# Low parts of the latent keys made by GpSimd beside other groups of expert chunks

## The chip, the cores and the metric

The kernel runs on one core of a Trainium2 chip. The metric is the device time of one execution in microseconds (us), from the first to the last instruction and what lies around them; the time of a kernel is the median of its runs.

## What is computed

Two layers of a transformer, each of cross attention and a mixture of experts, on `x` of 2 x 1024 tokens and 256 features; every part adds to `x`. Two of the four parts bear on the change.

The first mixture of experts (8 experts, three layers of 256 x 256 with ReLU, the best two of eight by a gate), cut short:

```python
vals, idx = jax.lax.top_k(probs, 2)
h = relu(einsum('bsd,edo->ebso', x, w1) + b1)
h = relu(einsum('ebso,eop->ebsp', h, w2) + b2)
y = relu(einsum('ebso,eop->ebsp', h, w3) + b3)
v = einsum('ebso,bse->eo', y, w_tok)     # one vector per expert
out = einsum('bse,eo->bso', ind, v)
```

The second attention, whose queries and keys pass through latents of 96 and 64 numbers, in 16 heads against 77 keys:

```python
kv_c, qc = kv @ w_kv_comp, q @ w_q_down
scores = (q_nope . k_nope + q_rope . k_rope) * scale
out = softmax(masked scores) @ v @ w_out
```

## The kernel before

All engines have their own hand-written instruction streams, tied by semaphores; the order on each is the order in the code. The program goes through first attention, gate and routing, the first experts, second attention, and second experts.

**The first experts.** The routed tokens are laid into 39 chunks of 128 slots (`NCH`), each of one expert. They run in 13 groups of three chunks (`NSTR` = 3); `it` counts groups from 0 to 12, `s` the chunk in a group, and the text names groups by `it`. The loops are unrolled. In group `it`:

- GpSimd gathers the rows of the chunks with an indirect DMA each (L548) into `g0`, one buffer per `s`. The gather of a group waits until TensorE has transposed the rows of the group before it out of that buffer (L547). TensorE transposes one group ahead, so GpSimd's code for group `it` runs where TensorE passes from group `it` - 2 to group `it` - 1.
- TensorE (`chunks`, L1691 to L1698) does the first and second layers of the three chunks, 24 matmuls each (L1691), then the third layer (L1698) chunk by chunk with the transposes of the next group's rows between (L1679). The first layer of chunk `s` waits for the staged weights of that chunk and for VectorE to have taken the result of the same chunk of the group before out of PSUM (`l_sb`).
- ScalarE evicts with ReLU (L771), and copies the transposed rows (L766).
- VectorE (`chunks`) does, in this order: three register loads of the next experts' numbers (L1125); one part of the attention mask (L1151 to L1160, in groups 1 to 5); two low parts of `vw` (L1165, in groups 6 to 11); copies of biases and weights of the next group into `stage` (L1129, L1130), each of which waits for ScalarE's second layer of that chunk; then for each chunk the addition of the third bias (L1135, one input in PSUM; its semaphore is `l_sb`), ReLU and weight (L1139), and the sum into `vsum` (L1145), of which that of one chunk comes behind the bias of the next.

**Split constants.** The second attention multiplies in the format fp32r with a high and a low part of each operand. The latent keys `anope` (96 x 2464) are split in four parts of 616 columns (`ANC` = 4): ScalarE makes the high parts `an_hi` in groups 1 and 2 (L782, `HI_STEPS`), GpSimd the low parts `an_lo` = `anope` - `an_hi` (L552), one per group, behind the third gather of that group. TensorE waits for all four (`const_lo`) only when the experts are over, before the first scores. VectorE makes the low parts of `vw`.

```python
LO_STEPS = {it: (2 * it - 12, 2 * it - 11) for it in range(6, 12)}
pe.wait_ge(sC["const_lo"], ANC)
```

Of the kernel before, what the change touches and what calls it, by code (L numbers as in the profile page):

```python
# [28 lines left out]
NSTR = 3  # L29
# [43 lines left out]
def build(nc, io):  # L73
# [3 lines left out]
    ALU = mybir.AluOpType  # L77
# [3 lines left out]
    with ExitStack() as st:  # L81
        def sb(name, shape, dt=F32):
            return st.enter_context(nc.sbuf_tensor(name, shape, dt))

        def sem(name):
            return st.enter_context(nc.semaphore(name))
# [37 lines left out]
        anope = sb("anope", [DQ, B, H, LK])  # L124
# [36 lines left out]
        def sb(name, shape, dt=F32):  # L161
# [75 lines left out]
        an_hi = sb("an_hi", [DQ, B, H, LK], F32R)  # L237
# [37 lines left out]
        an_lo = sb("an_lo", [DQ, B, H, LK], F32R)  # L275
# [62 lines left out]
        sC = {n: sem("c_" + n) for n in (  # L338
            "const_hi const_lo vw_lo mask_ready lo_done qlo kvc_ps kvc_sb kn_ps kn_sb v_ps v_sb a_ps a_sb kr_ps kr_sb kr_mul vw_ps "
            "vw_sb zero rstd xn_ready xT_ps xT_sb qc_ps qc_sb rope_ps rot_ready s_ps mask_done max_done sub_done exp_done "  # L340
            "sum_done rsum_done norm_done pta_ps ptb_ps pta_ev ptb_ev out_ps x_ready stats").split()}
# [12 lines left out]
        def an_part(t, p):  # L354

            return t[:].rearrange("p b h k -> p (b h k)")[:, AW * p:AW * p + AW]
# [13 lines left out]
        ANC = 4  # L370
# [95 lines left out]
        def _(pool):  # L466
# [74 lines left out]
            for c in range(NCH):  # L541
                it, s = c // NSTR, c % NSTR
                if c == NSTR:
                    pool.wait_ge(sB["rowhot_used"], 4)
                    nc.gpsimd.memset(vsum[:], 0.0).then_inc(sB["vsum_zero"], 1)
                if it:
                    pool.wait_ge(sB["tp_ps"], NSTR * (it - 1) + s + 1)  # L547
                pool.indirect_dma_start(out=g0[:, s, :], out_offset=None, in_=io["xn_dram"],  # L548
                                        in_offset=bass.IndirectOffsetOnAxis(ap=tok_i[:, c:c + 1], axis=0)).then_inc(gathered[s], 16)
                if s == NSTR - 1 and 3 <= it < 3 + ANC:  # L550
                    pool.wait_ge(sC["const_hi"], it - 2)
                    nc.gpsimd.tensor_tensor(an_part(an_lo, it - 3), an_part(anope, it - 3), an_part(an_hi, it - 3), ALU.subtract).then_inc(sC["const_lo"], 1)  # L552
            def latents_lo(i, s):
                m = 2 * i + s
                wait(pool, sC["qc_sb"], m + 1)
                wait(pool, sC["s_ps"], 2 * m - 2)
                nc.gpsimd.tensor_tensor(qc_lo[:, s % 2, :], qc[:, s % 2, :], qc_hi[:, s % 2, :], ALU.subtract).then_inc(sC["qlo"], 1)
# [1403 lines left out]
```

## Time and profile before

| | us |
|---|---|
| median of 3 runs | 672.77 (672.08 to 674.91) |
| the profiled execution | 669.78 |
| its span, first to last instruction | 668.0 |
| TensorE busy | 627.5 (94%) |
| VectorE busy | 489.3 (73%) |
| ScalarE busy | 265.9 (40%) |
| GpSimd busy | 230.8 (35%) |

All times in the rows are from the start of the span of the profiled execution. PE is TensorE, DVE is VectorE, ACT is ScalarE, POOL is GpSimd. Idle time ahead of a row stands in brackets with what ended it. The matmuls of the experts' groups 1 to 11 begin at 209.6 us, and the last group's third layer ends at 317.

### The profile page before, as it was taken

Reading aid. Unit: us, or ns where it says so; the run is one execution under the profiler, and the core shown is the slowest. Engines: PE = TensorE matmul, PEld = TensorE weight load, DVE = VectorE, ACT = ScalarE, POOL = GpSimd, SP = SyncE. Lnnn points to the kernel's source line nnn. Section 1 sums busy time; section 2 is a strip of 40 time slices with the busy share of each in tenths; the row PEclk is TensorE's granted clock in tenths of the full one; section 3 lists DMA queues with packets and bytes.
Section 4 is the critical chain, followed back from the end, with each engine's and each line's share of the span. In section 5 each row is a group of like instructions: output and inputs, shape, how many; then the busy total and the mean of one; then the engine's idle time right before and its main releaser. Section 6 shows DMA issues by size and latency. Waiting matters only on the chain.

```text
span 668.0 us, 12929 instructions
## 1 busy us (share of the span) xinstructions
PE 627.5 (94%) x4480; PEld 570.5 (85%) x4480; DVE 489.3 (73%) x1254; ACT 265.9 (40%) x789; POOL 230.8 (35%) x286
## 2 busy tenths in 40 slices
PE   7599999999979989999889999999999987999996
PEld 6488888867869979999689999999999976888885
DVE  5867777764645987775567978877877865888885
ACT  1156565656325756655112323233232321332322
POOL 0531221233442553330134554445445451222211
PEclk9789999998689999999789999999999987999999
DMA  8990000040021111111400000000000000000000
GB/s 244 349 232 2 1 2 1 1 134 10 0 96 40 49 49 36 45 43 24 127 1 1 1 1 1 1 1 1 2 1 1 1 1 0 18 24 20 23 26 24
DMA packets 24245, 27.30 MB, mean 41 GB/s; under 512 B 4851, under 2 KB 22325, under 8 KB 23925
## 3 DMA queue, kind: packets, MB, share of 16 engines
q1 hardware_dynamic: 20197, 19.26, 9.6%
q0 software_dynamic: 1872, 5.11, 2.8%
q10 hardware_dynamic: 2112, 2.10, 1.0%
q8 instruction: 37, 0.61, 0.4%
q14 instruction: 27, 0.22, 0.1%
HBM read 22.27 MB, written 4.19 MB: 40 GB/s over the span
## 4 chain that ended last, share of the span: by engine, by line
PE 82%; DVE 8%; issue 4%; DMA 2%; POOL 2%; ACT 1%; DVEq 0%; SPq 0%; POOLq 0%; ACTq 0%
PE ps L1871 12%; PE ps L1801 10%; PE ps L1691 10%; PE ps L1779 9%; PE ps L1513 5%; PE ps L1788 4%; PE ps L1794 4%; PE ps L1698 4%; PE ps L1554 2%; PE ps L1471 2%; PE ps L1646 2%; PE ps L1503 2%; PE ps L1769 2%; DMA x<-in_x 1%; PE ps L1486 1%
## 5 line engine op out<-in xcount | busy, mean ns | idle before, releaser
L1801 PE MATMUL ps<-krbd,rot 128*128 128x154 f32 x512 | 79.2, 298 | 0.0
L1691 PE MATMUL ps<-work,b 128*128 128x128 f32 x624 | 75.0, 280 | 2.9 <-DVE work L1135 2.2
L1691 PEld LDWEIGHTS ps<-work,b 128*128 128x128 f32 x624 | 73.0, 196 | 4.0 <-issue 2.4
L1801 PEld LDWEIGHTS ps<-krbd,rot 128*128 128x128 f32 x512 | 72.5, 194 | 0.0
L548 POOL DMA_INDIRECT lg_all<-xn_dram,tok_i x39 | 39.4, 1009 | 72.4 <-PE ps L1679 56.7
L771 ACT ACTIVATE work<-ps,bst 128x128 f32<-128x128 f32 x156 | 48.7, 363 | 30.3 <-PE ps L1691 30.3
L582 POOL TENSOR_TENSOR pc<-pc,pmax 128x616 f32<-128x616 f32 x32 | 38.9, 1217 | 60.8 <-DVE pmax L1269 60.8
L578 POOL TENSOR_TENSOR pc<-pc,psm 128x616 f32<-128x616 f32 x32 | 39.9, 1245 | 43.5 <-DVE psm L1277 43.5
L1257 DVE TENSOR_TENSOR rot<-ps,trig 128x512 f32<-128x512 f32 x64 | 43.9, 686 | 7.9 <-PE ps L1788 7.6
L1779 PE MATMUL ps<-vw_hi,pcT_hi 128*128 128x256 f32 (+1 forms) x160 | 48.4, 303 | 0.0
L1779 PE MATMUL ps<-vw_hi,pcT_lo 128*128 128x256 f32 (+1 forms) x160 | 46.0, 287 | 0.0
L1779 PE MATMUL ps<-vw_lo,pcT_hi 128*128 128x256 f32 (+1 forms) x160 | 45.3, 283 | 0.0
L1871 PE MATMUL ps<-we_hi,xhi 128*128 128x512 f32 x128 | 43.6, 422 | 0.0
L834 ACT ACTIVATE pc<-pc 128x616 f32<-128x616 f32 x32 | 23.0, 717 | 49.7 <-POOL pc L582 49.7
L827 ACT ACTIVATE pcT_hi<-ps 128x384 fp32r<-128x384 f32 x32 | 15.6, 488 | 67.3 <-PE ps L1769 67.1
L1788 PE MATMUL ps<-qc,wr 96*128 96x128 f32 x256 | 41.0, 284 | 1.1 <-ACT qc_hi L816 1.1
L1871 PE MATMUL ps<-we_lo,xhi 128*128 128x512 f32 x128 | 40.6, 399 | 0.0
L1871 PE MATMUL ps<-we_hi,xlo 128*128 128x512 f32 x128 | 40.6, 399 | 0.0
L1698 PE MATMUL ps<-w,work 128*128 x156 | 39.8, 380 | 0.0
L1358 DVE SCALAR_TENSOR_TENSOR acc<-ps,gates,acc 128x256 f32<-128x256 f32 x80 | 38.3, 479 | 1.3
L1788 PEld LDWEIGHTS ps<-qc,wr 96*128 96x128 f32 x256 | 36.4, 200 | 1.7 <-issue 0.9
L610 POOL TENSOR_TENSOR xlo<-xnT,xhi 128x256 fp32r<-128x256 f32 x16 | 11.8, 735 | 75.1 <-ACT xhi L868 75.1
(267 smaller groups left out, 1607.3 us busy)
## 6 DMA issues: line engine op xcount, KB each, us to landing
w<-in_L_ffn_w SPq DMA_DIRECT2D x6, 1024.0 KB
x<-in_x ACTq DMA_DIRECT2D x4, 512.0 KB, 8.9
xn_dram<-xng SPq DMA_DIRECT2D x16, 128.0 KB, 1.8
we<-in_L_ffn_We SPq DMA_DIRECT2D x2, 1024.0 KB, 6.9
out<-y SPq DMA_DIRECT2D x16, 128.0 KB, 1.7
trig<-in_c_trig SPq DMA_DIRECT2D x1, 1024.0 KB, 10.1
b<-in_L_xattn_w_out SPq DMA_DIRECT2D x1, 1024.0 KB, 10.9
b<-in_L_ffn_b SPq DMA_DIRECT2D x1, 1024.0 KB, 4.7
```

Source lines behind the costliest of these rows:

```text
L548: pool.indirect_dma_start(out=g0[:, s, :], out_offset=None, in_=io["xn_dram"], in_offset=bass.IndirectOffsetOnAxis(ap=tok_i[:, c:c + 1], a ...
L578: nc.gpsimd.tensor_tensor(pc[:, c], pc[:, c], bcast(psm[:, c], 2, LK), ALU.mult).then_inc(sC["norm_done"], 1)
L582: nc.gpsimd.tensor_tensor(pc[:, c], pc[:, c], bcast(pmax[:, c], 2, LK), ALU.subtract).then_inc(sC["sub_done"], 1)
L771: last = nc.scalar.activation((h1, h2)[l][:, s, m], ps[:, 3 * l + s, P * m:P * m + P], ACT.Relu, bias=bst[:, s, l, m:m + 1])
L1257: nc.vector.tensor_tensor(rot[:, g], bcast(ROPE[g % 2].rearrange("p (h q) -> p h q", h=2), 1, 2), bcast(trig[:, :, bass.ds(P * j, P)], 2, ...
L1358: nc.vector.scalar_tensor_tensor(acc[:, u], ps[:, e // 2, D * (e % 2):D * (e % 2) + D], gates[:, u, e:e + 1], so_far, ALU.mult, ALU.add).t ...
L1691: last = nc.tensor.matmul(ps[:, 3 * l + s, P * m:P * m + P], stage[:, s, l, k, P * m:P * m + P], (hx, h1)[l][:, s, k, :], start=k == 0, st ...
L1698: last = nc.tensor.matmul(ps[:, s, D:2 * D], h2[:, s, m, :], w0[:, bass.ds(e, 1), HIDDEN, m, :].squeeze(1), start=m == 0, stop=m == DK - 1)
L1779: last = nc.tensor.matmul(ps[:, 7, 0:D], a[r, c, j, :], w[r, u, c, j, :], start=c == 0 and j == 0 and t == 0, stop=c == 1 and j == NJ - 1 ...
L1788: last = nc.tensor.matmul(ROPE[g % 2][:, P * q:P * q + P], wr[:, 2 * g + q, :], qc[:, v, :], start=True, stop=True)
L1801: last = nc.tensor.matmul(ps[:, g, 2 * LK * q:2 * LK * (q + 1)], rot[:, g, w, q, :], krbd[:, w, v].rearrange("p a k -> p (a k)"), start=Fa ...
L1871: last = nc.tensor.matmul(ps[:, g, :], a[:, u, k, :], by_k(w)[:, k, 2 * D * g:2 * D * g + 2 * D], start=t == 0, stop=t == len(terms) - 1)
```

## The change

The subtraction L552 stands in GpSimd's code of groups 6 to 9 in place of groups 3 to 6, three groups later; its parts, its operands, its semaphore and what waits for it are the same. No other line differs.

```diff
-                if s == NSTR - 1 and 3 <= it < 3 + ANC:
-                    pool.wait_ge(sC["const_hi"], it - 2)
-                    nc.gpsimd.tensor_tensor(an_part(an_lo, it - 3), an_part(anope, it - 3), an_part(an_hi, it - 3), ALU.subtract).then_inc(sC["const_lo"], 1)
+                if s == NSTR - 1 and 6 <= it < 6 + ANC:
+                    pool.wait_ge(sC["const_hi"], it - 5)
+                    nc.gpsimd.tensor_tensor(an_part(an_lo, it - 6), an_part(anope, it - 6), an_part(an_hi, it - 6), ALU.subtract).then_inc(sC["const_lo"], 1)
```

On GpSimd, in the first experts, the kernel before has this order; L548 is the gather of one chunk, three of them a group, `vsum` is the sum that is cleared behind group 0's gathers, and L552 the subtraction:

```order
L545 MEMSET vsum 128x2048
L548 DMA lg_all<-xn_dram,tok_i 128x256 x9
L552 TENSOR_TENSOR an_lo<-anope,an_hi 96x616
L548 DMA lg_all<-xn_dram,tok_i 128x256 x3
L552 TENSOR_TENSOR an_lo<-anope,an_hi 96x616
L548 DMA lg_all<-xn_dram,tok_i 128x256 x3
L552 TENSOR_TENSOR an_lo<-anope,an_hi 96x616
L548 DMA lg_all<-xn_dram,tok_i 128x256 x3
L552 TENSOR_TENSOR an_lo<-anope,an_hi 96x616
L548 DMA lg_all<-xn_dram,tok_i 128x256 x18
```

Nine gathers, those of groups 1 to 3, stand ahead of the first subtraction. The same place on GpSimd in the changed kernel:

```order
L545 MEMSET vsum 128x2048
L548 DMA lg_all<-xn_dram,tok_i 128x256 x18
L552 TENSOR_TENSOR an_lo<-anope,an_hi 96x616
L548 DMA lg_all<-xn_dram,tok_i 128x256 x3
L552 TENSOR_TENSOR an_lo<-anope,an_hi 96x616
L548 DMA lg_all<-xn_dram,tok_i 128x256 x3
L552 TENSOR_TENSOR an_lo<-anope,an_hi 96x616
L548 DMA lg_all<-xn_dram,tok_i 128x256 x3
L552 TENSOR_TENSOR an_lo<-anope,an_hi 96x616
L548 DMA lg_all<-xn_dram,tok_i 128x256 x9
```

Nine gathers moved from behind the four subtractions to ahead of them; the order on every other engine is that of before.

## Rows read from the trace of the kernel before

**Rows 1.** Stretches between starts of third layers: length, busy time (count) by engine, granted clock

```profile
core 0: us, PE busy (x) PEld busy (x) DVE busy (x) ACT busy (x) POOL busy (x), PEclk, DMA share, GB/s
...
227.10:236.06 8.96, 8.87 (x69) 8.23 (x68) 8.27 (x17) 6.24 (x18) 4.75 (x5) 1.00 0.18 50
236.06:244.97 8.91, 8.87 (x67) 8.00 (x65) 7.14 (x13) 5.20 (x16) 4.48 (x5) 1.00 0.15 45
244.97:257.09 12.12, 9.35 (x69) 8.57 (x69) 9.91 (x22) 4.89 (x15) 4.46 (x5) 1.00 0.12 32
...
sum 99.41, PE 96.51 PEld 90.39 DVE 79.62 ACT 61.29 POOL 37.56; mean PE 8.77 PEld 8.22 DVE 7.24 ACT 5.57 POOL 3.41
```

**Rows 2.** Timeline of TensorE: first and second layers (start us, us, engine, line)

```profile
218.33 5.52 PE L1691 MATMUL ps<-work,b 128*128 128x128 f32 x48
...
226.94 5.87 PE L1691 MATMUL ps<-work,b 128*128 128x128 f32 x48
...
235.90 5.82 PE L1691 MATMUL ps<-work,b 128*128 128x128 f32 x48
...
245.73 2.02 PE L1691 MATMUL ps<-work,b 128*128 128x128 f32 x16 [0.75 <-DVE work L1135]
249.20 1.13 PE L1691 MATMUL ps<-work,b 128*128 128x128 f32 x8 [1.45 <-DVE work L1135]
```

**Rows 3.** Timeline of GpSimd: three of the four subtractions, and a gather

```profile
220.22 1.50 POOL L552 TENSOR_TENSOR an_lo<-anope,an_hi 96x616 fp32r<-96x616 f32 x1
225.21 1.34 POOL L548 DMA_INDIRECT lg_all<-xn_dram,tok_i  x1 [3.48 <-PE ps L1679]
...
237.76 1.51 POOL L552 TENSOR_TENSOR an_lo<-anope,an_hi 96x616 fp32r<-96x616 f32 x1
...
246.66 1.50 POOL L552 TENSOR_TENSOR an_lo<-anope,an_hi 96x616 fp32r<-96x616 f32 x1
```

**Rows 4.** VectorE's lines L1145 and L1139: durations in ns, minimum/median/maximum

```profile
L1145 DVE TENSOR_TENSOR vsum<-vsum,work x39: 405/411/2246, 209.3 to 318.5; 128x256 f32 x39
...
L1139 DVE TENSOR_SCALAR work<-work,wslot x39: 336/343/2233, 208.5 to 318.0; 128x256 f32<-128x256 f32 x39
```

**Rows 5.** Timeline of VectorE beside the four subtractions, groups 1 to 5

```profile
216.77 0.42 DVE L1135 TENSOR_TENSOR work<-ps,b 128x256 f32<-128x256 f32 x1
...
219.78 2.25 DVE L1145 TENSOR_TENSOR vsum<-vsum,work 128x256 f32 x1
221.94 1.43 DVE L1154 TENSOR_TENSOR negm<-iok,seg 128x1232 f32<-128x1232 f32 x1
...
225.63 0.42 DVE L1135 TENSOR_TENSOR work<-ps,b 128x256 f32<-128x256 f32 x1
...
228.65 2.22 DVE L1145 TENSOR_TENSOR vsum<-vsum,work 128x256 f32 x1
...
234.89 0.41 DVE L1135 TENSOR_TENSOR work<-ps,b 128x256 f32<-128x256 f32 x1
...
237.20 2.23 DVE L1139 TENSOR_SCALAR work<-work,wslot 128x256 f32<-128x256 f32 x1
...
241.46 1.44 DVE L1158 TENSOR_TENSOR negm<-negm,below 128x1232 f32<-128x1232 f32 x1 [1.47 <-issue]
...
246.28 2.18 DVE L1145 TENSOR_TENSOR vsum<-vsum,work 128x256 f32 x1
...
251.68 0.80 DVE L1160 TENSOR_SCALAR negm<-negm 128x1232 f32<-128x1232 f32 x1 [1.47 <-issue]
```

**Rows 6.** Timeline of VectorE in groups 6 and 7, with no subtraction beside it

```profile
260.61 1.29 DVE L1165 TENSOR_TENSOR vw_lo<-vw,vw_hi 128x512 fp32r<-128x512 f32 x2 [1.80 <-issue]
...
267.13 0.43 DVE L1145 TENSOR_TENSOR vsum<-vsum,work 128x256 f32 x1
269.03 1.03 DVE L1165 TENSOR_TENSOR vw_lo<-vw,vw_hi 104x256 fp32r<-104x256 f32 x2 [1.46 <-issue]
```

**Rows 7.** A later stretch, where the second attention begins; columns as in rows 1

```profile
325.60:336.00 10.40, 9.31 (x40) 8.36 (x40) 6.84 (x14) 0.82 (x3) 2.45 (x7) 0.51 0.03 2
```

## Prediction

> **What bounds the kernel now.** I read the busy shares first (TensorE 94%), then the chain of waits, which runs mostly on TensorE. The change lies in the first experts, so the next view is their groups as stretches, each cut where TensorE begins its third layers [rows 1]. The eleven stretches last 99.41 us. Three stand out: 8.96, 8.91 and 12.12, together 29.99. The other eight share 69.42, or 8.68 each; TensorE is busy all the time in them, at the full granted clock. So the three long ones cost 29.99 - 3 x 8.68 = 3.95 us, of which the longest has 12.12 - 8.68 = 3.44 and the other two 0.28 and 0.23.
>
> In the longest, TensorE twice waits for VectorE's addition of the bias: 0.75 us at 245.73 and 1.45 at 249.20 [rows 2]; what is left of the 3.44 are waits that follow from it, since the second layer cannot begin before the first of the last chunk. Why VectorE is late there shows when its rows are laid beside the four subtractions on GpSimd, three of which stand in rows 3 [rows 3, 5]. Each subtraction takes 1.50 us, and by each of the four there is one VectorE instruction of 2.18 to 2.25 us. Everywhere else the same instructions take 0.41 (L1145) and 0.34 (L1139); the maxima of both lines, 2.25 and 2.23, are these rows [rows 4]. Each ends within 0.3 us behind the subtraction. So a subtraction holds up one instruction of VectorE for some 1.8 us: 2.25 - 0.41 = 1.84, and so on.
>
> **Where such a stop costs something.** What matters is which instruction it catches. At 219.78 and 228.65 it is L1145 of the third chunk, the last of a group. Behind it VectorE does three register loads in which its datapath is idle anyway: in group 6, with no subtraction near, L1145 starts at 267.13 and the next work at 269.03, 1.90 us later [rows 6]. With the stop it is 219.78 to 221.94, 2.16 [rows 5]. The loads go on under the stop, so 1.84 us of stop delay VectorE by 0.26. At 237.20 the stop catches L1139, one instruction earlier. The loads cannot begin until it is through, and the 1.47 of idle time still follows [rows 5]: the whole 1.89 is lost. VectorE then enters its next group so late that the fourth stop, at 246.28, falls ahead of the third chunk's bias, and TensorE stands for it [rows 2].
>
> How late VectorE is, I measure by the start of its first bias addition against the start of TensorE's next group. Group 1: 216.77 against 218.33, 1.56 ahead. Group 2: 225.63 against 226.94, 1.31 ahead. Group 3: 234.89 against 235.90, 1.01 ahead [rows 2, 5]. The first two lead to the cheap stop, the third to the dear one. The loss of lead comes from the mask parts: from first bias to first bias, VectorE needs about 2.1 for the copies, 3.4 for the sums, 1.5 for the loads and 1.43 for the mask part, 8.6 with the steps between, as much as TensorE's 8.68. It can hold its place in groups 2 to 4, but regain nothing. An estimate from rows 5 and 6.
>
> **The change, part by part.**
>
> 1. *Removed: the stops at groups 1 to 4 of VectorE.* Without them VectorE's mask groups run at about TensorE's pace. The 0.26 twice and the 1.89 are gone, so in group 4 no addition is late. That gives back 3.44. The two short excesses, 0.28 and 0.23, I cannot tie to a wait for VectorE; they lie in stretches with a subtraction, but so does the stretch at 220, which has none. Their bounds are 0 and 0.51; nothing is nearer to one end, so I take the middle, 0.26.
>
> 2. *Added: the same four stops three groups later*, at VectorE's ends of groups 4, 5, 6 and 7. Nothing makes a subtraction cheaper: 4 x 1.50 on GpSimd, which idles between gathers. Its place in a group is the same, about 1.9 us behind TensorE's start [rows 2, 3]. What stands behind it on VectorE is now shorter: 0.80 of mask (group 5), then 1.29, 1.03 and 1.03 of low parts (groups 6 to 8) in place of 1.43 three times and 0.80 [rows 5, 6]. At the first, VectorE comes out of three mask groups without regaining lead, so I give it the 1.31 of group 2: cheap stop, 0.26, and the 0.80 behind it leaves 0.6 of spare. From there the lead is 1.56 again: stops of group 1's kind. Ahead of the 1.29 the undisturbed idle time is 1.80 in place of 1.46, which covers the stop whole. The two of 1.03 leave 0.4 each against 1.43, more than 0.26. So on the path: 0 for each of the four. Bounds: 0, and 3.44 once if one of them catches L1139 as at 237.20.
>
> 3. *Moved past: gathers*; each subtraction goes behind the nine of three more groups. The first gather behind a subtraction waited 3.48 us for TensorE's transposes, GpSimd idle [rows 3], so a subtraction ahead of it makes nothing later. The new wait on ScalarE's high parts is met long before: these were there for the subtractions at 220 to 247. TensorE's wait for all four low parts comes behind the experts; the last subtraction now ends near 246.66 + 3 x 8.68 + 1.50 = 274, some 40 us ahead of the experts' end.
>
> The sum: 3.44 + 0.26 - 0 = 3.70. Against the profiled execution's own time, 669.78 - 3.70 = 666.1. The median of the runs is 672.77, 3.0 above that one; I carry the difference over: **669.1**, or 0.55% less.
>
> **A rule weighed against the rows.** The rows show VectorE held though it began first: L1145 at 219.78 against 220.22, L1139 at 237.20 against 237.76 [rows 3, 5]. So an instruction that starts up to 0.56 ahead of the subtraction's row is caught. The Trainium skill, page "SBUF — State Buffer", section "Who interferes with whom", states that VectorE and GpSimd share a port pair, that whichever of the two starts first has it for its whole instruction, and that the other waits. By that rule and the recorded starts the subtraction would have to wait and VectorE would lose nothing; the sum would be 3.95 at the most, with the first rival at half the chance that I give it. The trace agrees on the stop (four of four) and not on who comes first, so the rows decide; a row of GpSimd may begin later than the work that it stands for.
>
> **The rivals.**
>
> *The stop that costs moves along.* If VectorE leaves the three mask groups with a lead near 1.0 and not 1.3, the first new stop catches L1139, the next falls ahead of a bias, and TensorE loses its 3.44 again, three groups later. For it: in group 3 the lead was 1.01, and a start between 1.31 and 1.01 is not shown. Against it: that lead followed two stops of 0.26, now gone, and 0.80 stands behind the first. Time: 672.77 - 0.26 = 672.5, or 672.8 with nothing regained. This is also the time if the change does not do what it says, say if the mask parts alone make VectorE late.
>
> *More than one.* The low parts refill VectorE for six groups. If the lead is not regained by the 0.80, each further stop can catch an early instruction: the same 3.44, two or three times instead of once. Two give 672.77 + 3.44 - 0.51 = 675.7, three 679.1: slower from two on, and by over 0.5% from three. Against it: groups 6 to 8 kept pace in the trace of before, with idle time left [rows 6].
>
> *The clock gives it back.* Where the second attention begins, TensorE has 10.40 us at a granted clock of 0.51 (the level of 1.2 GHz) [rows 7]. Work that comes 3.7 us earlier meets it in another phase. Runs of the same kernel spread from 672.08 to 674.91; half of that, 1.4, either way is the price: 667.7 or 670.5.
>
> **How the numbers follow.** The forecast, 669.1 with some 0.5 either way for the unexplained excesses: 0.70. The costly stop moves along, 672.5: 0.14. The clock moves it by 1.4, either way: 0.11. Several costly stops, 675.7 and more: 0.05. A range from 667.4 (all of 3.95 regained, and 1.4 of clock) to 673.0 leaves out the last case and a little of the others. A measurement of this kernel can tell about 0.5%, 3.36 us, from no change. The forecast is only 0.3 beyond it: I count 0.48 of its 0.70 as faster, 0.22 as the same; the clock case adds 0.05 and 0.06, the moved stop 0.14 to the same, several stops 0.02 to the same. Faster 0.53, same 0.44, slower 0.03.
>
> **What would show each step.** After: eleven even stretches of 8.6 to 8.8, none of 12; TensorE with no wait for L1135 in the groups; four VectorE instructions of 2.2 us, all of them L1145, ahead of L1160 and L1165; L1139's maximum near 0.6. Wrong would be: one of the four on L1139 or ahead of a bias; a stretch of 12 near 256 to 275; or no 2.2 us rows at all, in which case something else than the subtraction made them.

## The result

In the first comparison the changed kernel took 664.32 us (median of 4 runs, 663.32 to 666.87) against 672.42 for the kernel before (4 runs, 671.62 to 674.91): a ratio of 0.9879 with a 95% interval of 0.9841 to 0.9917. I had forecast 669.1 with a range of 667.4 to 673.0: the direction was right, the gain of 8.1 us is more than twice what I gave and the time lies below the range.

Two repeats with more runs gave a smaller gain: ratios of 0.9918 (0.9889 to 0.9948) and 0.9928 (0.9897 to 0.9959). The runs together:

| kernel | runs | mean us | median us | time at 1.2 GHz, mean us |
|---|---|---|---|---|
| before | 83 | 671.2 | 670.8 | 71.4 |
| changed | 25 | 666.0 | 665.7 | 69.5 |

The last column is worked out for each run from its span and its mean granted clock: 2 x span x (1 - clock), since the clock has the two levels of 2.4 and 1.2 GHz. The four runs of the kernel before in the first comparison are not among the 83; with them its mean is 671.3. The gain is 5.2 us in the means, 0.8%, and as much on the one chip that ran most of them (60 runs of the kernel before, mean 671.4, and 21 of the changed one, 666.3). The rest of the first comparison's 8.1 us is luck of the draw: it took dear runs of the one kernel and three cheap ones among four of the other.

### The profile page after: what moved, and what is told of

Read it like the earlier page. It is cut to its first block, busy times and chain, and to the rows that moved or that the text cites. A ratio compares the mean times of both kernels' runs of the same rounds, so it can differ in the third digit from the quotient of the medians.

```text
span 662.4 us, 12929 instructions
## 1 busy us (share of the span) xinstructions
PE 625.4 (94%) x4480; PEld 569.7 (86%) x4480; DVE 489.1 (74%) x1254; ACT 266.3 (40%) x789; POOL 231.0 (35%) x286
## 4 chain that ended last, share of the span: by engine, by line
PE 85%; DVE 6%; issue 3%; DMA 3%; POOL 2%; ACT 0%; SPq 0%; POOLq 0%; ACTq 0%; DVEq 0%
PE ps L1871 12%; PE ps L1691 11%; PE ps L1801 10%; PE ps L1779 9%; PE ps L1513 5%; PE ps L1698 5%; PE ps L1788 4%; PE ps L1794 4%; PE ps L1554 2%; PE ps L1471 2%; PE ps L1646 2%; PE ps L1503 2%; PE ps L1769 2%; DMA x<-in_x 1%; PE ps L1679 1%
## 5 line engine op out<-in xcount | busy, mean ns | idle before, releaser
L548 POOL DMA_INDIRECT lg_all<-xn_dram,tok_i x39 | 39.5, 1014 | 68.3 <-PE ps L1679 52.7
L771 ACT ACTIVATE work<-ps,bst 128x128 f32<-128x128 f32 x156 | 48.9, 364 | 26.3 <-PE ps L1691 26.3
L1513 PEld LDWEIGHTS ps<-vbd,prT 128*128 128x128 f32 (+1 forms) x320 | 37.0, 192 | 0.5 <-DVE xs L1013 0.5
```

The costliest lines, as they stand in the source:

```text
L771: last = nc.scalar.activation((h1, h2)[l][:, s, m], ps[:, 3 * l + s, P * m:P * m + P], ACT.Relu, bias=bst[:, s, l, m:m + 1])
L1513: last = nc.tensor.matmul(O_[:, c, h0:h0 + nh, :].rearrange("p h v -> p (h v)"), prT[0:rows(j), c, j, :], vbd[0:rows(j), u, c, j, h0:h0 + ...
```

## The profile after

The profiled execution took 664.18 us, its span 662.4, 5.6 less than before. The groups of the first experts, as in [rows 1]. The cuts there and here are called starts of the third layers, but lie 3.4 us behind them, where TensorE has ended the third layers of a group; the lengths are the same to 0.01 us.

```profile
core 0: us, PE busy (x) PEld busy (x) DVE busy (x) ACT busy (x) POOL busy (x), PEclk, DMA share, GB/s
...
226.87:235.49 8.62, 8.62 (x69) 8.16 (x68) 6.47 (x16) 6.25 (x18) 3.00 (x4) 1.00 0.14 43
235.49:244.57 9.08, 8.87 (x69) 8.23 (x68) 7.27 (x18) 5.22 (x16) 3.32 (x4) 1.00 0.17 49
244.57:253.18 8.61, 8.61 (x69) 8.15 (x68) 8.13 (x17) 4.92 (x15) 4.49 (x5) 1.00 0.16 46
...
sum 95.47, PE 95.26 PEld 89.98 DVE 79.79 ACT 61.45 POOL 37.70; mean PE 8.66 PEld 8.18 DVE 7.25 ACT 5.59 POOL 3.43
```

The eleven stretches sum to 95.47 in place of 99.41: 3.94 less. That of 12.12 is gone. One of 9.08 stands out, and no subtraction lies in it: TensorE is idle for 0.21 us there, while its weight loads wait 0.40 us for ScalarE's eviction (L771). This stretch is 8.8 to 9.1 us long in all the kernels of this text that add no work to it, with or without a subtraction beside it, so that short excess (0.23 before) is no work of the subtractions. The other one (0.28, in the stretch from 227.10) is: 8.82 to 8.97 us in the five profiles that have the first two subtractions whole and in their old places, 8.61 to 8.73 in the nine others. How a stop of VectorE gets at TensorE there stays open.

Two of the four subtractions, and what VectorE has beside all four, from the timelines of both engines (as [rows 3] and [rows 5]):

```profile
246.32 1.49 POOL L552 TENSOR_TENSOR an_lo<-anope,an_hi 96x616 fp32r<-96x616 f32 x1
...
254.94 1.49 POOL L552 TENSOR_TENSOR an_lo<-anope,an_hi 96x616 fp32r<-96x616 f32 x1
```

```profile
245.87 2.23 DVE L1145 TENSOR_TENSOR vsum<-vsum,work 128x256 f32 x1
248.03 0.79 DVE L1160 TENSOR_SCALAR negm<-negm 128x1232 f32<-128x1232 f32 x1
249.05 0.17 DVE L1129 COPY bst<-bT 128x4 f32 x1 [0.23 <-DVE negm L1160]
...
254.50 2.22 DVE L1145 TENSOR_TENSOR vsum<-vsum,work 128x256 f32 x1
256.72 1.29 DVE L1165 TENSOR_TENSOR vw_lo<-vw,vw_hi 128x512 fp32r<-128x512 f32 x2
...
263.11 2.22 DVE L1145 TENSOR_TENSOR vsum<-vsum,work 128x256 f32 x1
265.25 1.01 DVE L1165 TENSOR_TENSOR vw_lo<-vw,vw_hi 104x256 fp32r<-104x256 f32 x2
...
271.72 2.23 DVE L1145 TENSOR_TENSOR vsum<-vsum,work 128x256 f32 x1
```

All four stops are there, as long as before, and all four catch L1145, the last instruction of a group; the next work follows at once, with no idle time, since the register loads went on under the stop. Line L1139 over the whole execution, against a maximum of 2233 ns in [rows 4]:

```profile
L1139 DVE TENSOR_SCALAR work<-work,wslot x39: 336/341/571, 208.4 to 314.0; 128x256 f32<-128x256 f32 x39
```

So the stops were neither fewer nor shorter; they stand where they cost nothing. Beyond the groups the pair of profiles differs by 1.5 us more, between 342 and 357 us of the kernel before, where a stretch at the low clock lasted 3.4 us in place of 6.8.

## Experiments

### The changed kernel again

> The changed kernel once more, with more rounds, to size what is beyond the experts' groups. Theory of the clock's phase: the time of both kernels spreads by the length of the low-clock stretches behind the experts, so the difference to the kernel before lies between 3.9 us (the groups alone) and 8.1 (first result), and the profiled execution shows groups of 8.6 to 8.8 with the gain of 3.9, whatever the rest does. Rival, a steady gain of the change beyond the groups: 8.1 again, with runs close together.

> The changed kernel a third time, beside the other three on one chip, so that they can be compared with it. If the first result (664.3) was four lucky runs, the median is near 665.7 again and the difference to before 5 to 6 us; if the change gives 8 us, near 664.

Measured: 665.68 (9 runs) against 671.05, and 666.98 (12 runs) against 670.64. The gain of the second is 3.7 us, less than the 5 to 6 expected, and that of the first 5.4, both below the first comparison's 8.1. The eleven stretches sum to 95.55 and 95.51 us in their profiles: the groups give the same each time. The low-clock stretch behind the experts, which looked like a gain in the first pair of profiles, was 6.8 us in the first of these profiles and 3.4 in the second, with the same kernel: it belongs to the run and not to the change.

### Which stop costs: the subtractions one and two groups later

```diff
-                if s == NSTR - 1 and 6 <= it < 6 + ANC:
-                    pool.wait_ge(sC["const_hi"], it - 5)
+                if s == NSTR - 1 and it in (4, 5, 6, 7):
+                    p = (4, 5, 6, 7).index(it); pool.wait_ge(sC["const_hi"], p + 1)
```

and the same with (5, 6, 7, 8). The subtraction's line, not shown, takes part `p`.

> The subtractions one group later than before only (groups 4 to 7). Theory of the lead: at the first, VectorE's lead is 1.55 us and the stop catches L1145; at the second it is 1.22 less 0.26, near 1.0, and the stop catches L1139, as in the kernel before, with the mask part of group 4 behind it; the next falls ahead of a bias and one group's stretch is near 12 us: about 3.5 us above the changed kernel in the groups, 668 or more in all. Rival, each stop costs its share by what work stands behind it: three of the four stops beside mask parts, about three quarters of 3.9, 2.9 us, spread over the groups, none of 12.

> The subtractions two groups later than before (groups 5 to 8). Theory of the lead: the first stop comes at group 3's end with a lead of 1.22 us, nothing lost ahead of it, and catches L1145; the second, at group 4's end, finds a lead near 1.3 and catches L1145 too; all groups 8.6 to 8.8 and the time that of the changed kernel, 664.3, within 0.5. Rival, cost by what work stands behind: two stops beside mask parts, half of 3.9, 2 us above the changed kernel.

Measured: 671.05 (12 runs), no gain at all, for groups 4 to 7; 666.38 (12 runs, mean 666.8), the whole gain within the noise, for groups 5 to 8. The 664.3 that I expected there came from the first four runs and was too low. The eleven stretches, which the later stages cannot blur, sum to 100.72 and 95.87 us, against 99.41 before and 95.47 in the changed kernel. One group of difference decides. VectorE's timeline with groups 4 to 7:

```profile
229.45 2.23 DVE L1145 TENSOR_TENSOR vsum<-vsum,work 128x256 f32 x1
...
235.69 0.41 DVE L1135 TENSOR_TENSOR work<-ps,b 128x256 f32<-128x256 f32 x1
...
238.01 2.23 DVE L1139 TENSOR_SCALAR work<-work,wslot 128x256 f32<-128x256 f32 x1
242.27 1.44 DVE L1158 TENSOR_TENSOR negm<-negm,below 128x1232 f32<-128x1232 f32 x1 [1.47 <-issue]
...
247.09 2.17 DVE L1145 TENSOR_TENSOR vsum<-vsum,work 128x256 f32 x1
```

TensorE's timeline of the same kernel:

```profile
236.71 5.83 PE L1691 MATMUL ps<-work,b 128*128 128x128 f32 x48
...
246.54 2.02 PE L1691 MATMUL ps<-work,b 128*128 128x128 f32 x16 [0.75 <-DVE work L1135]
250.00 1.13 PE L1691 MATMUL ps<-work,b 128*128 128x128 f32 x8 [1.44 <-DVE work L1135]
251.69 4.49 PE L1691 MATMUL ps<-work,b 128*128 128x128 f32 x24 [0.56 <-issue]
```

It is the picture of the kernel before, though its second stop is now the dear one and not its third. VectorE's lead in group 3 is 236.71 - 235.69 = 1.02 us, and the stop catches L1139. With groups 5 to 8 the lead there was 1.25 (234.53 against 235.78). VectorE's rows, then TensorE's:

```profile
234.53 0.42 DVE L1135 TENSOR_TENSOR work<-ps,b 128x256 f32<-128x256 f32 x1
...
237.53 2.23 DVE L1145 TENSOR_TENSOR vsum<-vsum,work 128x256 f32 x1
239.68 1.43 DVE L1158 TENSOR_TENSOR negm<-negm,below 128x1232 f32<-128x1232 f32 x1
```

```profile
235.78 2.84 PE L1691 MATMUL ps<-work,b 128*128 128x128 f32 x24
```

So the same stop at the same place in the program, ahead of the same mask part, is free at a lead of 1.25 us and dear at 1.02. The rival, that a stop costs by the work behind it, falls: it had 2 us for groups 5 to 8, where the groups took 0.4 more than in the changed kernel, and no long stretch for groups 4 to 7, where one took 13.65.

### The first two stops of the kernel before, and halves

```diff
+                if s == NSTR - 1 and it in (3, 4, 8, 9):
+                    p = (3, 4, 8, 9).index(it); pool.wait_ge(sC["const_hi"], p + 1)
```

> The first two subtractions where the kernel before has them (groups 3 and 4), the other two where the changed kernel has its last two (groups 8 and 9). Theory of the lead: the first two stops catch L1145 and delay VectorE by 0.26 each, TensorE never waits; groups of 8.6 to 8.9 and the time of the changed kernel, 665.5 by its runs so far, within 1. Rival, each stop costs by the work behind it: two of the four beside the mask parts, half of 4 us, 667.5.

```diff
+                if s == NSTR - 1 and 3 <= it < 3 + 2 * ANC:
+                    cut = lambda t: t[:].rearrange("p b h k -> p (b h k)")[:, AW // 2 * (it - 3):AW // 2 * (it - 2)]; pool.wait_ge(sC["const_hi"], (it - 1) // 2)
+                    nc.gpsimd.tensor_tensor(cut(an_lo), cut(anope), cut(an_hi), ALU.subtract).then_inc(sC["const_lo"], 1)
```

(TensorE then waits for `2 * ANC` of them.)

> The subtractions cut into eight halves (308 columns), in groups 3 to 10, from the same place as before: all the subtractions' work, half of it beside the mask parts. Theory of the lead: each stop is about half as long (0.9 us in place of 1.8), shorter than the register loads behind L1145, so no lead is lost, none catches L1139, and the time is that of the changed kernel, 665.5 within 1. Rival, the stop itself is what costs, wherever it falls: 8 stops of 0.9, as much as before, 671.

Measured: 665.11 (9 runs, mean 665.6) and 664.26 (8 runs, mean 665.1), both the changed kernel's time within the noise; the second median is 0.2 below the band that I had given. The eleven stretches sum to 95.93 and 95.59 us. A half as GpSimd has it, and the stop on VectorE by it:

```profile
237.58 0.84 POOL L552 TENSOR_TENSOR an_lo<-anope,an_hi 96x308 fp32r<-96x308 f32 x1
```

```profile
237.14 1.57 DVE L1145 TENSOR_TENSOR vsum<-vsum,work 128x256 f32 x1
```

The stop is 1.57 - 0.41 = 1.16, more than the 0.9 expected, and still shorter than the loads behind it. Eight such stops, four of them beside the mask parts, cost nothing: VectorE's lead stays at 1.55 in group 2, where the two whole stops of before leave 1.31. With the first two whole stops alone TensorE never waits for VectorE, as expected; the one trace of them is 0.35 us in the stretch of group 3 (8.96 in place of 8.61), the short excess of before. The subtractions need not move if they are small enough.

### The same delay without any stop

```diff
-                for m in range(DK):
+                for m in list(range(DK)) * (5 if it == 4 and l == 0 and s == 0 else 1):
```

(in `hidden_layer`)

> The changed kernel, in which the first layer of one chunk in group 4 is multiplied five times in place of once (same result): 32 matmuls more, 32 x 0.11 = 3.6 us of busy TensorE. It brings the later stages back to about the times of the kernel before without any stop of VectorE. Theory of the clock's phase: the stretch at 1.2 GHz near 347 us is as long as before again (6.8 in place of 3.4 us), so the time is 3.6 + 1.7 = 5.3 us or more above the changed kernel, near 670. Rival, the rest of the gain comes with the moved subtractions themselves: 3.6 us above the changed kernel, 667.9.

Measured: median 667.93 (12 runs, mean 668.9), 2.2 above the changed kernel's median and 2.9 above its mean; the groups took 3.3 us more in the profile, so nothing is left for the later stages. In the profile the stretch near 347 us did last 6.8 us, as the theory of the phase has it, but the unchanged kernel shows both lengths too, and in the runs the 5.3 us of that theory are not there. A delay of TensorE by 3.6 us of work does not bring back the kernel before.

### A delay in which TensorE stands

```diff
-                wait(dve, sB["h_sb"], HIDDEN * NSTR * (it - 1) + NSTR + s + 1)
+                wait(dve, sB["h_sb"], HIDDEN * NSTR * (it - 1) + NSTR + s + 1) if (it, s) != (5, 0) else dve.wait_ge(sB["tp_sb"], NSTR * 6)
```

> The changed kernel, in which VectorE waits once, ahead of the weights of group 5, until ScalarE has copied the last transposed rows of that group: TensorE stands still for some 3.3 us at the start of group 5, as in the kernel before, and no stop of VectorE by a subtraction is other than in the changed kernel. Theory A, the still TensorE brings the clock down in the groups in some runs, as the row of 251 us of the kernel with groups 4 to 7 shows: the mean is 5 us or more above the changed kernel, with a low-clock stretch between 245 and 260 in some runs. Theory B, it costs its own time alone: 3.3 us above, 668.8.

Measured: 673.80 (mean 673.75, 12 runs), 7.7 us above the changed kernel's mean; the groups of the profile took 7.5 more. I had the size wrong: TensorE stood for 4.90 us, since the late VectorE ran into the subtraction of that group, which held one of its small copies (L1129) for 1.75 us. TensorE's timeline, and windows on the stretch at the low clock and behind it:

```profile
254.78 8.04 PE L1691 MATMUL ps<-work,b 128*128 128x128 f32 x48 [4.90 <-DVE work L1135]
```

```profile
253.10:259.90 6.80, 5.12 (x24) 5.15 (x25) 4.97 (x13) 1.25 (x4) 0.00 (x0) 0.50 0.00 0
260.00:264.00 4.00, 4.00 (x34) 3.83 (x33) 2.01 (x6) 2.56 (x9) 0.00 (x0) 1.00 0.00 0
```

The 48 matmuls took 8.04 us in place of 5.5: the clock was at 0.50, 1.2 GHz, for 6.8 us from 253.10, while TensorE still stood. So 4.90 us of standing and 2.5 of slower matmuls make nearly all of the 7.5. In the mean of the 12 runs the time at 1.2 GHz is 77.6 us, 7.8 above the changed kernel on the same chip (69.8 in 21 runs), which is what such a fall in most of the runs would give.

Then the kernel before, twice more, unchanged, for this one thing:

> The kernel before once more, for its profile. Theory A, TensorE's still time in group 5 brings the clock down in some runs: a low-clock stretch between 245 and 260 us with a chance of about 0.4 in one profile, and then 1.7 us or more lost in the groups beyond the 3.9. Theory B: none, as in the first profile.

> As the run before it (a second profile of the kernel before): by theory A a low-clock stretch between 245 and 260 us with a chance of about 0.4, by theory B none.

Measured: 671.35 and 671.47. In the first, TensorE in group 5 (timeline, and windows):

```profile
250.39 1.13 PE L1691 MATMUL ps<-work,b 128*128 128x128 f32 x8 [1.44 <-DVE work L1135]
252.13 4.41 PE L1691 MATMUL ps<-work,b 128*128 128x128 f32 x24 [0.61 <-issue]
```

```profile
249.20:251.80 2.60, 1.13 (x8) 0.97 (x8) 2.06 (x6) 0.65 (x3) 0.15 (x1) 1.00 0.00 0
251.80:255.20 3.40, 3.07 (x14) 3.07 (x15) 0.91 (x2) 1.00 (x4) 0.00 (x0) 0.51 0.00 0
```

The second profile has the same waits and 2.94 us for the same 24 matmuls, the time that they took in the first trace of the kernel before, at a granted clock of 1.00:

```profile
252.93 2.94 PE L1691 MATMUL ps<-work,b 128*128 128x128 f32 x24 [0.61 <-issue]
```

So the waits that VectorE causes are followed by a fall of the clock in some runs, which costs 4.41 - 2.94 = 1.47 us. Of the four profiles with these waits (three of the kernel before, one of groups 4 to 7, whose 4.49 us at 251.69 is such a row) two have it. Of the seven without a still TensorE so far (three of the changed kernel, four of its variants) none has. Counts this small leave room for chance; the run with the longer wait is what makes the cause plain.

Last, the same delays with TensorE kept busy, by matmuls of the identity into a bank that nothing reads:

```diff
             def hidden_layer(it, l, s):
+                for _ in range({(5, 0, 0): 44}.get((it, l, s), 0)):
+                    nc.tensor.matmul(ps[:, 7, 0:P], ident[:], ident[:], start=True, stop=True)
```

> The kernel with VectorE's one late wait (the run called stall, whose TensorE stood still for 4.9 us in its profile), with 44 matmuls of the identity by itself (44 x 0.11 = 4.8 us, into a PSUM bank that nothing reads) put where TensorE stood. The delay is the same, TensorE is busy in it. Theory A, stillness brings the clock down: no low-clock stretch in the groups, a mean 4.9 us above the changed kernel (666.0), 670.9. Theory B, the late wait costs by itself: as the run called stall, 673.8.

and in the kernel before, with `{(5, 0, 0): 6, (5, 0, 2): 13, (5, 1, 2): 5}`:

> The kernel before, with its stops and waits as they are, and 6, 13 and 5 such matmuls put where TensorE stands in group 5 (0.75, 1.45 and 0.57 us). Theory A: the groups take as long as before, but the clock does not fall in them in any run; the mean is about 1.4 us below the kernel before (the mean of whose runs is 671.4), 670.0. Theory B, the clock there does not matter: 671.4.

Measured: 674.95 (mean 674.67) and 670.38 (mean 670.97), 12 runs each. I had mis-sized the filling: each such matmul stands as two of 0.11 us in the trace, so 44 of them fill 9.8 us and not 4.8, and the 24 in the kernel before 5.3 in place of 2.8.

```profile
246.18 9.99 PE L1684 MATMUL ps<-ident 128*128 128x128 f32 x88
```

So the times alone do not answer to the expectations, but with the size put right the first pair separates the theories. By the profiles' groups, 9.8 us of filling cost 9.8 (105.26 against 95.47), and 4.9 of standing cost 7.5. In the runs the filling costs 674.7 - 666.0 = 8.7, standing 7.7. The time at 1.2 GHz is 68.5 us with the filling and 77.6 with the still TensorE; the two ran on different chips, but these differ by 3.5 in the kernel before, and not by 9. Neither filled profile has a low-clock stretch in the groups.

The second kernel does not separate them. With the filling its groups take 100.96 us, 1.6 more than the kernel before without a fall of the clock and 0.4 more than with one. Against the 23 runs of the kernel before on the same chip, the mean is 671.0 to 670.5 and the time at 1.2 GHz 67.5 to 68.9, which lies within the noise (the latter has a standard error of 1.8).

## Why the prediction was right or wrong

**What bounds the kernel, and the stops: right.** One instruction of VectorE held for 1.8 us by each subtraction, two of the four nearly free, the third dear, the fourth ahead of a bias: the kernels with other places bear each of it out. The first two alone cost no more than 0.35 us in one stretch (median 665.1), and whether the one at group 3 costs turned on VectorE's lead, 1.02 or 1.25.

**The change in the groups: right, a little low.** Removed 3.44 and 0.26 of the unexplained, together 3.70; measured 3.94, at the upper bound of 3.95. The two unexplained excesses do not share the 0.26: 0.35 went in one stretch, and the other grew by 0.17. The four new stops cost 0, as forecast, but one part of that is luck. For group 4 I gave VectorE a lead of 1.31; it was 1.55, because TensorE's stretch there was 9.08. In group 3 the lead was down to 1.22 without any stop, and VectorE then needed 8.76 us to its next first bias. With a stretch of 8.62, as most others have it, the lead would have been some 1.1 (an estimate), between the 1.02 at which a stop was dear and the 1.25 at which it was free.

**The first two rivals: not here, but near.** The stop that moves along is what one group (groups 4 to 7) would have given: 671.05. I put its chance at 0.14 from the lead; for groups 5 to 8 and 6 to 9 it did not occur.

**The rule of who comes first: the rows decided rightly.** In the new place too, L1145 began at 245.87 against 246.32 on GpSimd and was held. The rows give starts and not the moment at which either engine asked first, so they rule out only the rule by recorded starts.

**The step that failed: the level and the spread of the runs.** The sum ended in two terms taken from three runs: the 3.0 us carried over from the profiled execution to a median of 672.77, and the clock's 1.4 us either way. Both were mis-sized. The 83 runs of the kernel before have a mean of 671.2 and spread from 667.0 to 676.6, so three or four of them place a median badly. With 671.2 as the base the same range would have begun at 665.8 in place of 667.4; the mean of the changed kernel, 666.0, lies inside that, and the median of the first four runs, 664.3, still below.

**The clock: a sign that I had not given it.** I had it as a shift by phase, either way. The still TensorE that the change takes away is followed by a fall of the clock in some runs, at 1.5 us each. Over all runs the time at 1.2 GHz is 71.4 against 69.5 us, a difference with a standard error of 1.3. On the one chip that ran most, the kernels in which TensorE waits for VectorE (the kernel before and groups 4 to 7, 72 runs) have 72.3, and those in which it does not (the changed kernel and four variants, 62 runs) 69.8: 2.5 less, with a standard error of 1.0. Half of that, since work takes twice as long at 1.2 GHz as at 2.4, is some 1.2 us of the mean gain, an estimate with an uncertainty of about its half. That the clock falls behind a still TensorE is shown by the kernel with the late wait and its filled twin; the share of this gain is not.

The 4.8 us between 669.1 and 664.3 are then: 1.6 of base, 0.25 of groups, 1.7 by which the first four runs of the changed kernel lie below the mean of 25 (luck), and 1.25 that is left, near the clock's share. The mean gain of 5.2 is 3.9 from the groups, shown by the rows, and about 1.2 that fits the clock.

## What to carry to other kernels

A stop of one engine by another costs by what it catches: ask what the stopped instruction has behind it (here idle time of register loads, under which most of a stop is hidden), and how much lead it has over whoever waits. To find it, put the few longest instances of a line beside the other engine's instructions. If the waits of TensorE go, look for a fall of the clock behind them in several profiles, since it can come in some runs only. And take the level and the spread for a forecast from more than three runs.

## What the runs showed of the hardware that I had not expected

- A stop on VectorE's L1145 is some 0.3 us longer than the subtraction's row: 1.84 us for 1.50, and 1.16 for a half of 0.84. VectorE's instruction was held though its row began up to 0.58 us ahead of GpSimd's (238.01 against 238.59, with groups 4 to 7).
- Small copies are held too: L1129 with 4 elements per partition took 1.75 us in place of 0.17 in the kernel whose VectorE was late, a stop of 1.58 us.
- Behind TensorE's three waits in one group (0.75, 1.45 and 0.57 us in the kernel before) the granted clock was 0.51 to 0.52 for 3.4 us in two of four profiles; with 4.9 us of standing in one piece it was 0.50 for 6.8 us, in the one profile of that kernel.
